# First two blocks' W1 interleaved by groups of four columns, early loads in one ordered queue, tail loads one by one

## The diff under test

The first two blocks get an order of their own. W1 groups 0 to 3 of block 1 are done in halves of 256 tokens (token WH) among groups 0 to 4 of block 0, groups 4 to 7 of block 1 among groups 5 to 8 of block 0; V of block 0 then follows all 16 groups of block 0. Block 1's groups 8 to 15 come behind it, with all sixteen U of block 0 in m = 11 to 14 (before: two a group in m = 5 to 12). The gates of block 1 get 32 columns of their own in the gate bank, and four hidden tiles lie in the xa buffers. The norm's bias is a token RN apart from R1. The x pieces of block 1 go through the GpSimd queue between W1's pieces; V's weights, the fold weights and U's weights wait for XN of block 1. The x pieces of block 2 and the first xa tiles are issued by SyncE when V's weights have landed and Z(1, 1) is done. At the end U of block 8 is moved later by some places, and the x9 tiles are loaded one at a time at groups 3, 6, 9 and 12 of W1 of block 9.

```diff
+def first_tiles():
+    b1 = [('B1', 0, n, 0) for n in range(8)]
+    ...
+    return (b1[0:2] + r1[0:1] + b1[2:3] + rn[0:1] + xn[0:2] + b1[3:4] + r1[1:2]
+            + b1[4:5] + xp[0:1] + rn[1:2] + xn[2:4] + b1[5:6] + xp[1:2]
+            ...
+def first_blocks():
+    ...
+    o = w(0, 0) + e[0][0] + e[0][1] + e[0][2]
+    o += w(0, 1) + e[1][0]
+    o += w(0, 2) + e[0][3] + e[1][1] + e[1][2]
+    o += w(0, 3) + e[2][0] + e[1][3]
+    o += wh(0) + z(0, 0) + wh(1) + e[2][1] + e[2][2] + wh(2) + e[3][0]
+    o += e[2][3] + wh(3) + w(0, 4) + e[3][1] + e[3][2] + e[3][3]
+    o += wh(4, 5, 6, 7) + w(0, 5) + z(1, 0) + w(0, 6, 7)
+    o += w(1, 4) + z(0, 1) + w(1, 5, 6, 7) + w(0, 8) + z(1, 1)
+    o += w(0, 9, 10, 11, 12) + z(0, 2) + w(0, 13, 14, 15)
+    o += back_half(0)
+    ...
+    units = {11: range(0, 3), 12: range(3, 7), 13: range(7, 11),
+             14: range(11, 16)}
...
-    fill += x3[4] + wo[5] + u8[:2] + own[5] + u8[2:4] + x3[5]
-    fill += wo[6] + u8[4:5] + own[6] + u8[5:7] + x3[6]
+    fill += x3[4] + wo[5] + own[5] + u8[:2] + x3[5]
+    fill += wo[6] + own[6] + u8[2:3] + x3[6]
...
-    o += [('CE', 7, 3, 0)] + u8[7:9] + [('CT', 7, 0, 0)] + u8[9:12] + wo[7]
-    o += own[7] + u8[12:] + x3[7]
+    o += [('CE', 7, 3, 0)] + u8[3:6] + [('CT', 7, 0, 0)] + u8[6:9] + wo[7]
+    o += own[7] + u8[9:] + x3[7]
...
+                elif st == 'WH':
+                    h, m = divmod(b, 4)
+                    ...
+                    for k in range(16):
+                        if m == 0 and k % 8 == 0:
+                            t.wait_ge(S['xh'], 8 + 4 * h + 3 + k // 8)
+                        mm = t.matmul(
+                            pw[:, 0:256],
+                            w1s[:, 2048 * m + 128 * k:2048 * m + 128 * k + 128],
+                            xh[1][:, 512 * k + 256 * h:512 * k + 256 * h + 256],
+                            start=(k == 0), stop=(k == 15))
...
-            g.wait_ge(R['xsp'][5], 16)
-            for m in range(16):
+            g.wait_ge(R['xsp'][4], 16)
+            for m in range(3):
+                load_w1(m)
+            for n in range(8, 12):
+                load_x1(n)
+            load_w1(3)
+            for n in range(12, 16):
+                load_x1(n)
+            for m in range(4, 16):
                 load_w1(m)
             g.dma_start(out=wkv[:, :], in_=wkv_in[:, :]).then_inc(
                 S['wkvl'], 16)
+            g.wait_ge(S['xh2'], N_XN[('XN', 1, 3)])
             g.dma_start(out=vw[:, :], in_=v_in[:, :]).then_inc(S['vwl'], 16)
-            g.wait_ge(piece(15)[1], piece(15)[2])
             for f in range(3):
                 load_fold(f)
+            g.wait_ge(S['xh2'], N_XN[('XN', 1, 7)])
             g.dma_start(out=uw[:, :], in_=ur_in[:, :]).then_inc(S['url'], 16)
...
-                elif st == 'WO' and key == ('WO', 7, 3) and p == 1:
-                    g.wait_ge(S['wo'], N_WO[key])
-                    for i in range(4):
-                        g.wait_ge(R['x2s'][i % 2], 48 + 16 * (i // 2))
-                        g.dma_start(out=x9[i], in_=x2_d[4 + i]).then_inc(
-                            R['x2r'][i], 16)
+                elif st == 'W1' and a == 9 and p == 3 and b in X9_AT:
+                    i = X9_AT.index(b)
+                    g.wait_ge(S['w'], N_W1[key])
+                    g.wait_ge(R['x2s'][i % 2], 48 + 16 * (i // 2))
+                    g.dma_start(out=x9[i], in_=x2_d[4 + i]).then_inc(
+                        R['x2r'][i], 16)
...
                 elif st == 'V' and a == 0 and b == 0:
+                    y.wait_ge(S['vwl'], 16)
+                    y.wait_ge(S['z'], N_Z[('Z', 1, 1)])
+                    for i in range(3):
+                        load_xs(XS_LIST[2 + i])
                     for i in range(4):
                         load_xa(i)
```

More of the change, by code:

```diff
@@ L20 @@
         8: [10, 11], 9: [12], 10: [13], 11: [14, 15]}
-U_LATE = {m: [2 * (m - 5), 2 * (m - 5) + 1] for m in range(5, 13)}
 def attention_steps():
@@ L41, in tile_entry @@
     return [[('B1', b, 2 * t, 0), ('B1', b, 2 * t + 1, 0)],
-            [('R1', b, t, 0), ('XN', b, 2 * t, 0)],
+            [('R1', b, t, 0), ('RN', b, t, 0), ('XN', b, 2 * t, 0)],
             [('XN', b, 2 * t + 1, 0)],
             [('XP', b, 2 * t + h, 0) for h in range(2) if b < 2]]
-def phase1_order():
[L48 to L57, removed]
-        at = {}
[L60 to L64, removed]
+def first_tiles():
+    b1 = [('B1', 0, n, 0) for n in range(8)]
+    xn = [('XN', 0, n, 0) for n in range(8)]
+    xp = [('XP', 0, n, 0) for n in range(8)]
+    r1 = [('R1', 0, t, 0) for t in range(4)]
+    rn = [('RN', 0, t, 0) for t in range(4)]
+    return (b1[0:2] + r1[0:1] + b1[2:3] + rn[0:1] + xn[0:2] + b1[3:4] + r1[1:2]
+            + b1[4:5] + xp[0:1] + rn[1:2] + xn[2:4] + b1[5:6] + xp[1:2]
+            + r1[2:3] + b1[6:7] + rn[2:3] + xn[4:6] + xp[2:3] + b1[7:8]
+            + r1[3:4] + xp[3:4] + rn[3:4] + xn[6:8] + xp[4:8])
@@ new lines, in first_blocks, with w, wh, z @@
+def first_blocks():
+    e = [tile_entry(1, t) for t in range(4)]
+    def w(b, *ms):
+        return [('W1', b, m, 0) for m in ms]
+    def wh(*ns):
+        return [('WH', 1, n, 0) for n in ns]
+    def z(b, g):
+        return [('Z', b, g, 0)]
+    o = w(0, 0) + e[0][0] + e[0][1] + e[0][2]
[8 more added lines that the diff above has]
+    o += back_half(0)
+    at = {8 + 2 * t + i: tile_entry(2, t)[i] for t in range(4)
+          for i in range(2)}
+    for t in range(4):
+        at[9 + 2 * t] = at[9 + 2 * t] + tile_entry(2, t)[2]
+    units = {11: range(0, 3), 12: range(3, 7), 13: range(7, 11),
+             14: range(11, 16)}
+    o += [('T', 0, 0, 0), ('SP', 0, 2, 0), ('T', 0, 1, 0), ('SP', 0, 3, 0)]
+    for m in range(8, 16):
+        o.append(('W1', 1, m, 0))
+        if m == 8:
+            o.append(('WM', 0, 0, 0))
+        if m in (9, 10):
+            o += [('WU', 0, 0, 4 * (m - 9) + i) for i in range(4)]
+        if m == 12:
+            o.append(('Z', 1, 2, 0))
+        for u in units.get(m, ()):
+            o.append(('U', 0, u, 0))
+            if u in (3, 7):
+                o.append(('T', 0, 2 + u // 4, 0))
+        if m == 14:
+            o += [('FZ', 0, 0, 0), ('XH', 0, 0, 0)]
+        o += at.get(m, [])
+        if m == 15:
+            o += [('KT', 0, 0, 0), ('XH', 0, 1, 0)]
+    return o + back_half(1)
@@ L65, in phase1_order @@
+def phase1_order():
+    o = first_tiles() + first_blocks()
+    for b in range(2, NB):
+        at = {}
+        if b < NB - 1:
             at = {m: tile_entry(b + 1, m // 4)[m % 4] for m in range(16)}
         for m in range(16):
[L67 to L73, removed]
+            if m < 2:
+                o += [('T', b - 1, m, 0), ('SP', b - 1, 2 + m, 0)]
@@ L74, in phase1_order @@
             o.append(('W1', b, m, 0))
-            if b > 0 and m == (8 if late else 4):
+            if m == 4:
                 o.append(('T', b - 1, 2, 0))
-            if b > 0 and m == (10 if late else 7):
+            if m == 7:
                 o.append(('T', b - 1, 3, 0))
@@ L80, in phase1_order @@
                 o.append(('Z', b, m // 4 - 1, 0))
[L81 to L84, removed]
+            for u in U_AT.get(m, []):
+                o.append(('U', b - 1, u, 0))
+            if m == 12:
                 o += [('FZ', b - 1, 0, 0), ('XH', b - 1, 0, 0)]
             o += at.get(m, [])
[L87 to L95, removed]
+            if m == 14:
+                o.append(('KT', b - 1, 0, 0))
+            if m == 15:
+                o.append(('XH', b - 1, 1, 0))
             f = 14 * (b - 2) + m - 2
-            if b >= 2 and m >= 2 and f < 64:
+            if m >= 2 and f < 64:
                 o.append(('FQ', f // 2, f % 2, 0) if f < 32 else
@@ L291 @@
 ORDER = phase1_order() + phase2_order()
-X1_PIECES = (9, 10, 14, 15)
-N_XS = {n: i for i, n in enumerate(
-    n for n in range(6, 64) if n not in X1_PIECES)}
+X9_AT = (3, 6, 9, 12)
+N_XS = {n: i for i, n in enumerate([6, 7] + list(range(16, 64)))}
 XS_LIST = list(N_XS)
@@ L313 @@
 N_ZT, N_XP = count_of('ZT'), count_of('XP')
+N_WH, N_RN = count_of('WH'), count_of('RN')
 N_XN = count_of('XN', 'XH')
@@ L344, with paired @@
 N_XA = {k: n + 1 for n, k in enumerate(XA_LIST)}
+def paired(a, b):
+    return a == 1 and b < 8
+Z_PRIOR = {}
+for _pair in (False, True):
+    _groups = [k[1:] for k in N_Z if paired(k[1], 4 * k[2]) == _pair]
+    for _i, _k in enumerate(_groups):
+        if _i > 0:
+            Z_PRIOR[_k] = N_Z[('Z',) + _groups[_i - 1]]
 def one(d):
@@ L356 @@
            'WO': ('x2', N_WO), 'X3': ('x3e', N_X3), 'W1': ('relu', N_W1),
+           'WH': ('rlh', N_WH),
            'T': ('st_', N_T),
@@ L386, in place_banks @@
             name = 'S'
-        elif st == 'W1' and a < 8:
+        elif st == 'WH' or st == 'W1' and a < 8:
             name = 'W'
@@ L402 @@
 BANK, PRIOR = place_banks()
-SIGNALS = ('b1', 'r1', 'lnx', 'st', 'nb1', 'xh', 'w', 'relu', 'z',
+SIGNALS = ('b1', 'r1', 'lnx', 'st', 'nb1', 'xh', 'w', 'wh', 'relu', 'rlh', 'z',
```

(81 more changed lines are left out.)

## The program it belongs to

```python
x = x + 0.5 * ffn(layernorm(x))
x = x + attn(layernorm(x))
x = x + 0.5 * ffn(layernorm(x))

def ffn(x):                      # K = 8 experts of rank R = 64
    h = relu(x @ W1 + b1)        # 2048 x 2048
    alpha = softmax(h @ W2 + b2) # 8 gates per token
    vx = einsum('krd,bsd->bskr', V, x)
    uvx = einsum('kdr,bskr->bskd', U, vx)
    return einsum('bsk,bskd->bsd', alpha, uvx)

def attn(x):                     # 16 heads, latent keys and values of width 64
    Q = x @ Wq.T; latent_k = x @ Wk.T; latent_v = x @ Wv.T
    # causal softmax over q_to_latent(Q) . latent_k; a band of 64 is counted 1.5 times
    # v_up per head, then @ Wo.T
```

## Where the time went without the edit

| what | value |
|---|---|
| time, median of 3 runs | 1402.35 us (1395.87 to 1402.55) |
| the profiled execution's own time | 1394.38 us |
| its span on the slowest core, 1 | 1392.7 us |
| spans of the other cores | 1373.9 to 1385.6 us |
| TensorE matmul busy | 1307.7 us (94%) |
| VectorE, ScalarE busy | 576.1 us, 537.9 us |
| mean granted TensorE clock, core 1 | 0.987 |
| DMA share, 30 to 100 us | 0.99 to 1.10 in every stretch of 10 us |
| bytes moved, 30 to 100 us | 176 to 209 GB/s by stretch |
| a load of an xa tile, issue to landing, median | 6.6 us |

### One profiled run, no edit

How to read it: one execution, slowest core, us unless ns; L and a number is a source line. 1 busy time by engine, 2 the same in 40 slices (tenths; PEclk the granted TensorE clock), 3 DMA queues, 4 the chain that set the end, 5 groups by cost and what they waited for, 6 DMA issues and landing times.

```text
span 1392.7 us, 27967 instructions; the slowest of 8 cores (1373.9 to 1392.7 us)
## 1 busy us (share of the span) xinstructions
PE 1307.7 (94%) x9611; PEld 676.1 (49%) x9611; DVE 576.1 (41%) x1101; ACT 537.9 (39%) x997; POOL 92.9 (7%) x143
## 2 busy tenths in 40 slices
PE   3886999999999999989999999999999999999899
PEld 2443545445545444444454444555555555555344
DVE  5122163653644645634534337554632241125304
ACT  3330222332231222221321201577778777776110
POOL 3000100010010100100000000221001010000000
PEclk9998999999999999999999999999999999999999
DMA  9998774996996995996976615313451112126833
GB/s 206 194 193 149 120 180 110 174 231 122 182 247 138 199 201 141 170 201 163 252 225 185 187 45 146 77 62 122 122 166 50 61 62 96 58 62 204 300 117 121
DMA packets 154117, 210.29 MB, mean 151 GB/s; under 512 B 90112, under 2 KB 98560, under 8 KB 150144
## 3 DMA queue, kind: packets, MB, share of 16 engines
q1 hardware_dynamic: 138720, 167.59, 47.0%
q0 software_dynamic: 15264, 40.93, 17.6%
HBM read 174.44 MB, written 46.14 MB: 158 GB/s over the span
## 4 chain that ended last, share of the span: by engine, by line
PE 74%; DMA 12%; DVE 4%; SPq 4%; issue 3%; another core or an unknown queue 1%; ACT 1%; POOL 0%; DVEq 0%; ACTq 0%; POOLq 0%
PE ps_w L632 23%; PE ps_m L737 7%; PE ps_m L687 7%; PE ps_w L867 6%; PE ps_m L653 6%; PE ps_m L925 4%; PE ps_m L825 4%; DMA w1s<-w 3%; DMA xa<-xt 3%; PE ps_m L867 3%; DMA x2n_d<-xn 3%; PE ps_kv L900 2%; PE ps_x L900 2%; SPq L1476 2%; PE ps_m L698 2%
## 5 line engine op out<-in xcount | busy, mean ns | idle before, releaser
L632 PE MATMUL ps_w<-xh,w1s 128*128 128x512 bf16 x2048 | 463.8, 380 | 6.7 <-DMA w1s<-w 6.7
L632 PEld LDWEIGHTS ps_w<-xh,w1s 128*128 128x128 bf16 x2048 | 194.7, 98 | 237.4 <-issue 19.0
L1288 ACT ACTIVATE hb<-ps_w,cf_sb 128x512 bf16<-128x512 f32 x134 | 91.8, 685 | 445.4 <-PE ps_w L632 311.2
L687 PE MATMUL ps_m<-vw,xh 128*128 128x512 bf16 x512 | 148.1, 392 | 18.3 <-DMA vw<-varr 12.4
L737 PE MATMUL ps_m<-uw,sT 128*128 128x512 bf16 x608 | 148.8, 379 | 6.7 <-DVE x1buf L1042 2.7
L867 PE MATMUL ps_w<-w1s,kt_sb 65*128 65x512 bf16 x384 | 142.6, 382 | 3.1 <-DVE w1s L1205 0.8
L1340 ACT ACTIVATE q2l_sb<-ps_w 128x512 bf16<-128x512 f32 x192 | 112.5, 601 | 38.7 <-PE ps_kv L900 17.7
L1340 ACT ACTIVATE vupt_sb<-ps_w 128x512 bf16<-128x512 f32 x192 | 112.1, 602 | 26.0 <-PE ps_kv L900 12.8
L692 PE MATMUL ps_kv<-wkv_sb,xh 128*128 128x128 bf16 x512 | 114.7, 224 | 0.0
L1042 DVE SCALAR_TENSOR_TENSOR xa<-ps_m,sg,xa 128x512 f32<-128x512 f32 x96 | 71.5, 745 | 96.5 <-PE ps_m L737 90.1
L653 PE MATMUL ps_m<-xh,w1s 128*128 128x512 bf16 x416 | 102.2, 381 | 2.6 <-DVE xh L1245 1.7
(11 more groups left out here) (175 smaller groups left out, 1398.5 us busy)
## 6 DMA issues: line engine op xcount, KB each, us to landing
xa<-xt SPq DMA_DIRECT2D x128, 256.0 KB, 6.6
xsb<-xt SPq DMA_DIRECT2D x54, 512.0 KB, 9.0
w1s<-w_d SPq DMA_DIRECT2D x32, 512.0 KB, 3.3
x_d<-x1buf SPq DMA_DIRECT2D x12, 1024.0 KB, 5.3
w1s<-w POOLq DMA_DIRECT2D x16, 512.0 KB, 39.5
mix<-wq POOLq DMA_DIRECT2D x32, 256.0 KB, 8.5
mix<-wop POOLq DMA_DIRECT2D x32, 256.0 KB, 9.2
w_d<-w1s SPq DMA_DIRECT2D x16, 512.0 KB, 9.1
```

What stands on the lines that cost most here:

```text
L632: mm = t.matmul(pw[:, :], w1s[:, 2048 * b + 128 * k:2048 * b + 128 * k + 128], xh[a % 2][:, 512 * k:512 * k + 512], start=(k == 0), stop=( ...
L687: mm = t.matmul(pv[:, :], lhs, vw[:, 512 * k:512 * k + 512], start=(k == 0), stop=(k == 15))
L1288: s.activation(hb[b % 4][:, :], pw[:, :], AF.Relu, bias=b1[:, b:b + 1]).then_inc(S['relu'], 1)
```

## Forecast, written ahead of the run

In the first 120 us DMA engines are full and TensorE, which sets the end, waits for weights. Terms -22.6 - 1.5 + 3 + 4 - 2.5, given as about -19 us, less 2 us for unseen waits, gave 1385 us (1374 to 1397).

## Measured

The edit cost 0.62% of the run time.

The changed kernel is slower: 1409.15 us (median of 20 runs) against 1401.47 us for the kernel before beside it, ratio 1.0062, 95% interval 1.0042 to 1.0081. In some executions the cores of one die run several per cent longer at a lower granted clock; every ratio and mean span leaves these out, so a ratio can differ a little from the quotient of the medians.

A forecast was written before the change was run, and what follows sets the result against it.

The forecast's parts named there:

- 22.6 us of waits and slow clock taken away: First 120 us: TensorE's waits for V's weights (12.4 us) and W1's (6.7 us) go, with about 3.5 us of slow clock.
- V(0) would start without a wait for weights: Start of block 0's V: V's weights expected at about 100 us, ahead of V(0), removing a 12.4 us wait.
- V(0) at about 124 us: Start of block 0's V, half of block 1's W1 done; before, that state would have come at 145 us.
- 3 us of new waits: Ahead of V(0): new waits on block 1's x pieces, which must be there by 40 to 60 us; 3 us.
- The 4 us of new waits: Behind V(0): block 0's U come one per 1.7 us, an xa load takes 6.6 us; 4 us of new waits.
- The strongest way to no gain or a loss: Block 1's second half starved by late loads, each U waiting 1.5 us or more, block 2 late; about 1404 us.
- The clock: First 120 us: slow clock behind the old W1 and V waits, together about 3.5 us, counted as removed.
- The tail, 2.5 us of gain: End of kernel: a 1.9 us wait for W1 goes with the x9 burst; later U may fill another microsecond.
- The terms of the sum: Whole kernel: -22.6 - 1.5 + 3 + 4 - 2.5, given as about -19 us.

## Looking back

### Why the prediction was wrong

It forecast 1385 us from 22.6 us of waits and slow clock taken away, and the kernel got slower by 0.6%. The main cause of the measured outcome: block 0's folds (WM and WU, U's weights multiplied into the key and value projection) and U, with their loads, were pushed together behind group 8 of block 1, into too few TensorE groups for three-deep and four-deep load rings. In the changed kernel TensorE waits 23 us there in the mean of the cores (8.0 us for fold weights, 4.0 us ahead of U, 10.7 us ahead of KT, the key transposes that need all U of block 0; 1.5 us for folds before, and none for the others) and has 20 us at half clock up to the first KT (before: 0.4). With only this placement put into the kernel before, there were 13.6 us of such waits, the first KT came 16.2 us later and the time rose by 1.3% (0.4 to 2.1); with the folds moved into V(0) the changed kernel was level with the kernel before (ratio 0.9994), and with the U spread as well 0.3% faster (0.9971, 0.9943 to 0.9998).

- That V(0) would start without a wait for weights, and that the slow clock with it would go: right. The waits for V's weights (12.4 us) and W1's (6.7 us) are gone, and the time at half clock up to the end of block 0's V fell from 15.8 to 3.4 us per core. V's weights were there at about 105 us on the slowest core, not at 100, in time for V all the same.
- V(0) at about 124 us, against 145 us for the same state of the work before: too early by 5 us. It started at 129.3 us. W1 did start 2.5 us sooner, but TensorE waited 11.3 us instead of 4.7 for normed x between the first transposes and V(0), where 3 us of new waits were reckoned. The gain at this point was 15 us, not 21.
- The 4 us of new waits expected behind V(0), for block 1's second half with block 0's U: this is the step that failed, by a factor of five. It was 21 us of new waits and about 5 us of slow clock, 26 us in all. The sum had a rate for one stream only, 6.6 us for an xa load with three ahead. It named the fold weights and block 2's x as sharing the engines, but reckoned nothing for the four fold tokens in a row on three buffers (7.3 us of waits on the slowest core), nor for the xa loads that stand behind block 2's transposes in the same queue (the last ones issued at 216.7 us, the wait ahead of KT 10.2 us), nor for the DMA engines standing still from 132 to 160 us because all rings were full and the first consumer came at 158 us. That crowding folds and U makes most of the loss is shown by the runs; the shares of the three reasons are read from the traces.
- The strongest way to no gain or a loss was named as this kind of thing, block 1's second half starved behind V(0), at about 1404 us; all outcomes short of a gain of 0.5% had 18% together, a loss of over 0.5% had 6%. The place was right and the weight far too small. It gave the loss to the U, 1.5 us or more for each; the U waited 4.0 us in all, and the folds and KT, which it did not name, 18.7 us.
- The clock: each new wait was priced as its own length. The row behind the 5.1 us wait, a W1 group of 5.54 us where others take 3.6, shows what else it costs. By the Trainium skill, TensorE: Matmul & The Clock Gate, section "What's actually happening", the gate between the PLL and the array lets through a share of the pulses that depends on how busy the array has been recently; the trace agrees, with a granted clock of 0.74 from 160 to 180 us (half clock for 10.2 of the 20 us), where TensorE was busy for 12.98 of 20 us, and 1.00 from 130 to 160 us, where it was busy almost throughout.
- The tail, 2.5 us of gain: not to be told from nothing in the time. The wait for W1 is gone and the stretch from the last score matmul to the last U is 1.9 us shorter (112.5 to 110.6 us), 1.4 us with the tail changed alone, but that kernel measured 1.0011 (0.9977 to 1.0045).
- The terms of the sum add to -19.6 us where it says about -19; this changes nothing.

Not settled: with both repairs the first KT comes 9.7 us sooner than before the change, and the mean core span is only 3.5 us shorter. Two microseconds of the rest recur between the first and the last score matmul of every kernel with the new first blocks. One lies right behind the first KT, where a wait of 6.1 us is left ahead of it and the stretch to the next KT takes 92.3 us instead of 91.2. The others lie later in blocks 1 to 7, where single profiles of kernels with the same order differ by 6 us, perhaps in part because they come from different chips.

### What to carry to other kernels

When work is moved ahead to cover a wait, list what is left behind it. For each stream of loads that this rest consumes, compare how fast it is consumed with the depth of its ring and the time of one refill, for all streams together and in the order of the queue they share. A stretch in which the DMA engines stand still with every ring full is a sign of such crowding: what is missing is not bandwidth but a consumer. Here moving one consumer, eight fold tokens, into the stretch took the ratio from 1.0062 to 0.9994.

### What the runs showed of the hardware

That 8.0 + 4.0 + 10.7 us of waits in the 81 us between the end of block 0's V (the first T) and the first KT went with 20.4 us at half clock, and 3.9 us more behind them, had not been expected; before, the wait for V's weights, 12.4 us on core 1, stood beside most of the 15.8 us at half clock up to the first T. A load of 256 KB that has a median of 6.6 us over the kernel before took 8.6 and 9.1 us on the chain of the changed kernel in the crowded stretch. And the stretch from block 0's KT to block 7's differs by 6 us (632.8 and 638.7 us) between profiles of two kernels that have the same order there, so a difference of that size between single profiles shows nothing there.
